# Attention with relative positions on one core: contexts split straight from PSUM, the split passes of Yh moved behind outputs, all of Yh's low parts on VectorE

**Trace summary.** The page is one execution under the profiler, slowest core; times in us unless marked ns, Lnnn a source line. Parts: engine busy times, 40 slices in busy tenths (PEclk is TensorE's granted clock), DMA queues, the critical chain, the costliest instruction groups (busy, mean ns, idle before and its releaser), DMA issues. The chain is left out here.

```text
span 2954.2 us, 119623 instructions
## 1 busy us (share of the span) xinstructions
PE 2606.3 (88%) x54900; PEld 2108.5 (71%) x54900; DVE 2057.1 (70%) x3094; ACT 1699.0 (58%) x2980; POOL 1415.4 (48%) x621
## 2 busy tenths in 40 slices
PE   1999998988998998998988998589899898989997
PEld 1778777777777777777777876466676767766674
DVE  5577677667667677667667665686777768677773
ACT  1565565565565565565556565466665656666563
POOL 2244244244244244244235242686767668576761
PEclk9999999999999999999999999699999999999999
DMA  2242442442343352442344343567767776777763
GB/s 96 74 124 67 113 115 67 123 105 67 96 122 76 98 130 67 106 121 67 95 110 113 92 109 91 132 178 211 182 190 205 189 206 175 214 189 199 188 167 108
DMA packets 448615, 382.35 MB, mean 129 GB/s; under 512 B 307312, under 2 KB 374128, under 8 KB 448112
## 3 DMA queue, kind: packets, MB, share of 16 engines
q1 hardware_dynamic: 429680, 341.14, 45.4%
q10 hardware_dynamic: 18432, 33.56, 3.1%
HBM read 205.79 MB, written 168.82 MB: 127 GB/s over the span
## 5 line engine op out<-in xcount | busy, mean ns | idle before, releaser
L808 POOL TENSOR_TENSOR k_f<-k_f,negmax 128x1024 f32<-128x1024 f32 x128 | 302.9, 2395 | 867.3 <-DVE negmax L773 867.3
L444 PE MATMUL bank<-w_hi,x_hi 128*128 128x256 f16 x2048 | 578.5, 282 | 25.3 <-POOL x_lo L792 23.5
L444 PE MATMUL bank<-w_lo,x_hi 128*128 128x256 f16 x2048 | 572.6, 280 | 3.9 <-issue 3.9
L444 PE MATMUL bank<-w_hi,x_lo 128*128 128x256 f16 x2048 | 571.9, 279 | 0.0
L1251 POOL TENSOR_TENSOR x_f<-x_f,ones 128x1024 f32<-128x1024 f32 x127 | 299.8, 2360 | 260.7 <-DMA x_f<-y_scratch 256.1
L718 DVE TENSOR_TENSOR v_lo<-bank,v_hi 128x256 f16<-128x256 f32 x512 | 214.4, 421 | 283.3 <-ACT v_hi L579 281.0
L1203 DVE TENSOR_TENSOR yb_lo<-x_f,yb_hi 64x1024 f16<-64x1024 f32 x192 | 361.5, 1883 | 43.2 <-ACT yb_hi L1117 41.3
L578 ACT ACTIVATE k_f<-bank 128x256 f32<-128x256 f32 x512 | 200.0, 391 | 323.4 <-PE bank L444 322.1
L444 PEld LDWEIGHTS bank<-w_hi,x_hi 128*128 128x128 f16 x2048 | 297.8, 145 | 33.9 <-issue 25.0
L1050 PE MATMUL bank<-q,rc_both 128*64 128x64 f16 x4096 | 270.9, 244 | 42.8 <-DVE sy_lo L1214 20.9
L502 PE MATMUL bank<-q_hi,rr_hi 128*64 128x64 f16 x4096 | 234.9, 203 | 81.2 <-DVE ybn L758 45.7
(11 more groups left out here) (149 smaller groups left out, 8336.8 us busy)
## 6 DMA issues: line engine op xcount, KB each, us to landing
y_scratch<-yst SPq DMA_DIRECT2D x256, 256.0 KB, 4.4
x_f<-y_scratch SPq DMA_DIRECT2D x256, 256.0 KB, 5.8
q<-q_scratch SPq DMA_DIRECT2D x256, 256.0 KB, 4.2
x_f<-x SPq DMA_DIRECT2D x64, 512.0 KB, 5.7
q_scratch<-q_hi SPq DMA_DIRECT2D x128, 256.0 KB
q_scratch<-q_lo SPq DMA_DIRECT2D x128, 256.0 KB
x_res<-x SPq DMA_DIRECT2D x128, 256.0 KB, 4.8
out<-x_res ACTq DMA_DIRECT2D x128, 256.0 KB, 3.8
```

Source lines behind the costliest of these rows:

```text
L444: mm = pe.matmul(outs, lhs[a], rhs[m], start=first and n == 0, stop=last and n == 2, **kw)
L808: pool.tensor_tensor(kk, kk, negmax[:, :].unsqueeze(1).to_broadcast([P, 8, P]), ALU.add).then_inc(shifted, 1)
```

**Starting point.**

- median of three runs: 2961.77 us
- profiled execution, its own time: 2955.94 us
- its span: 2954.2 us
- TensorE matmul busy: 2606.3 us (88%)
- VectorE busy: 2057.1 us (70%)
- ScalarE busy: 1699.0 us (58%)
- GpSimd busy: 1415.4 us (48%)
- low parts of Yh on VectorE (L1203), 192 of 64x1024: 361.5 us, mean 1883 ns
- low parts of Yh on GpSimd (L1265), in the stretch 2100:2700 us, 36: 86.1 us, mean 2392 ns
- normalising passes of GpSimd (L1251, L1254), 254 in all: 585.5 us

**Reference program.**

```python
qkv = einsum('bcxy,oc->boxy', group_norm(x), w_qkv); q, k, v = split(qkv)   # each (b*H, DK, m)
k = softmax(k, axis=-1)
context = einsum('ndm,nem->nde', k, v)
content_out = einsum('nde,ndm->nem', context, q)
Px, Py = rel_rows / rel_columns picked by i - x                  # relative positions
Sx = einsum('ndxy,xid->nixy', q4, Px)
Yh = einsum('nixy,neiy->nexy', Sx, v4)
Yh = (Yh - mean) * rsqrt(var + eps) * gamma + beta               # over n, x, y: all images
Sy = einsum('ndxy,yid->nixy', q4, Py)
rel_pos_out = einsum('nixy,nexi->nexy', Sy, Yh)
out = x + einsum('bcxy,oc->boxy', content_out + rel_pos_out, w_out) + b_out
```

**Patch.** The context is no longer scaled into an fp32 tile and split from there: VectorE multiplies the reciprocal by the factor once (a 128x1 operation), writes the high part from PSUM, and computes the low part from PSUM with one fused multiply and subtract for each half. In the second stage, no split piece stands behind an Sy item any more (the first pair's own start apart): the pieces of the next pair stand behind ro2 to ro7, and the last chunk's two pieces behind ro0 and ro1 of the pair that uses them. All eight low pieces of a pair are on VectorE (before: six there, two on GpSimd). GpSimd only normalises.

```diff
 def context_out(dve, t):
                 dve.reciprocal(cden[:, :], ctx_ps[:, P:P + 1]).then_inc(ctx_out, 1)
-                dve.wait_ge(ctx_out, t * 5 + 2)
+                dve.wait_ge(ctx_out, t * 6 + 2)
+                dve.tensor_scalar(cden[:, :], cden[:, :], factors[:, 0:1], None, ALU.mult).then_inc(ctx_out, 1)
+                dve.wait_ge(ctx_out, t * 6 + 3)
                 for g in range(2):
                     s = slice(g * 64, g * 64 + 64)
-                    dve.tensor_scalar(cst[s, :], ctx_ps[s, g * 64:g * 64 + 64], cden[s, 0:1], factors[s, 0:1],
-                                      ALU.mult, ALU.mult).then_inc(ctx_out, 1)
-                dve.wait_ge(ctx_out, t * 5 + 4)
-                dve.tensor_copy(cst_parts[:, 0, :], cst[:, :]).then_inc(ctx_out, 1)
-                dve.wait_ge(ctx_out, t * 5 + 5)
-                dve.tensor_tensor(cst_parts[:, 1, :], cst[:, :], cst_parts[:, 0, :], ALU.subtract).then_inc(ctx_out, 1)
+                    dve.tensor_scalar(cst_parts[s, 0, :], ctx_ps[s, g * 64:g * 64 + 64], cden[s, 0:1], None,
+                                      ALU.mult).then_inc(ctx_out, 1)
+                dve.wait_ge(ctx_out, t * 6 + 5)
+                for g in range(2):
+                    s = slice(g * 64, g * 64 + 64)
+                    dve.scalar_tensor_tensor(cst_parts[s, 1, :], ctx_ps[s, g * 64:g * 64 + 64], cden[s, 0:1],
+                                             cst_parts[s, 0, :], ALU.mult, ALU.subtract).then_inc(ctx_out, 1)
...
-        SPLITS = {("ro", 1): ((0, 0),), ("ro", 2): ((0, 1),), ("ro", 3): ((1, 0),), ("sy", 0): ((1, 1),),
-                  ("ro", 5): ((2, 0),), ("sy", 4): ((2, 1),), ("ro", 7): ((3, 0), (3, 1))}
-
-        LO_DVE = 2 * (YC - 1)
-
+        SPLITS = {("ro", 2): ((0, 0),), ("ro", 3): ((0, 1),), ("ro", 4): ((1, 0),), ("ro", 5): ((1, 1),),
+                  ("ro", 6): ((2, 0),), ("ro", 7): ((2, 1),)}
+        LAST_SPLIT = {("ro", 0): ((3, 0),), ("ro", 1): ((3, 1),)}
         def splits(b, order, kind, hp, i):
-            out = [(b * HP, 0, c, h) for c, h in FIRST_SPLITS.get((kind, i), ()) if order is first_turn2 and hp == 0]
-            done = hp if kind == "ro" else hp - 1
-            if kind != "pr" and done >= 0 and (order is not final_turn2 or done + 1 < HP):
-                out += [(b * HP + done + 1, done + 1, c, h) for c, h in SPLITS.get((kind, i), ())]
+            out = []
+            if order is first_turn2 and hp == 0:
+                out += [(b * HP, 0, c, h) for c, h in FIRST_SPLITS.get((kind, i), ())]
+            elif kind == "ro":
+                out += [(b * HP + hp, hp, c, h) for c, h in LAST_SPLIT.get((kind, i), ())]
+            if kind == "ro" and (order is not final_turn2 or hp + 1 < HP):
+                out += [(b * HP + hp + 1, (hp + 1) % HP, c, h) for c, h in SPLITS.get((kind, i), ())]
             return out
...
 SyncE, ahead of loading Yh of the pair after next
-                                    sp.wait_ge(yb_lo_done, (b * HP + (hp + 1)) * LO_DVE)
-                                    sp.wait_ge(yb_lo_pool, (b * HP + (hp + 1)) * 2)
+                                    sp.wait_ge(yb_lo_done, (b * HP + (hp + 1)) * (2 * YC))
...
 TensorE, ahead of each two of outputs
-                            if i < RO - 2:
-                                pe.wait_ge(yb_lo_done, t * LO_DVE + (i + 2))
-                            else:
-                                pe.wait_ge(yb_lo_pool, t * 2 + 2)
+                            pe.wait_ge(yb_lo_done, t * (2 * YC) + (i + 2))
...
 VectorE
                         for piece in splits(b, order, kind, hp, i):
-                            if piece[2] < YC - 1:
-                                split_piece(*piece)
+                            split_piece(*piece)
...
 GpSimd (split_last and its calls are gone)
                 for t in range(1, NT):
-                    b, hp = t // HP, t % HP
-
-                    normalise(b, hp, range(2))
-                    if t > 1:
-                        split_last(t - 1, (hp - 1) % HP, t * (2 * YC) + 4)
-                    normalise(b, hp, range(2, YC))
-                split_last(NT - 1, HP - 1, NT * (2 * YC))
+                    normalise(t // HP, t % HP, range(YC))
```

More of the change, by code:

```diff
@@ L273, in attention_kernel @@
             cden = sb("cden", [P, 1], F32, p1)
-            cst = sb("cst", [P, DK], F32, p1)
             cst_parts = sb("cst_parts", [P, 2, DK], F16, p1)
@@ L376, in store_context @@
                 def store_context(t):
-                    sp.wait_ge(ctx_out, t * 5 + 6)
+                    sp.wait_ge(ctx_out, t * 6 + 7)
                     sp.dma_start(c_dram[t].rearrange("k p e -> p k e"), cst_parts[:, :, :]).then_inc(ctx_st, 16)
@@ L460, in context_piece @@
                         pe.wait_ge(p_lo_b, t * 2 + 2)
-                        pe.wait_ge(ctx_out, t * 5 + 1)
+                        pe.wait_ge(ctx_out, t * 6 + 1)
                     for y2 in range(4 * piece, 4 * piece + 4):
@@ L952, in attention_kernel @@
             yb_lo_done = sem("yb_lo_done", p2)
-            yb_lo_pool = sem("yb_lo_pool", p2)
             out_st = [sem(f"out_st{s}", p2) for s in range(XS)]
@@ L1255, in normalise @@
                                            ALU.add).then_inc(y_norm, 1)
[L1257 to L1268, removed]
                 normalise(0, 0, range(DVE_NORM[0]))
@@ L1272, in _ @@
                 pool.sem_inc(y_norm, 2 * len(DVE_NORM))
-                split_last(0, 0, 2 * YC)
                 for t in range(1, NT):
-                    b, hp = t // HP, t % HP
-                    normalise(b, hp, range(2))
-                    if t > 1:
-                        split_last(t - 1, (hp - 1) % HP, t * (2 * YC) + 4)
-                    normalise(b, hp, range(2, YC))
-                split_last(NT - 1, HP - 1, NT * (2 * YC))
+                    normalise(t // HP, t % HP, range(YC))
 def kernel(x, L0_conv_w_qkv, L0_conv_w_out, L0_conv_b_out, L0_conv_rel_rows, L0_conv_rel_columns,
```

**Estimate beforehand.** TensorE was taken to bound most of the kernel, with VectorE holding it up at one point of every pair in each stage. 2962 - 35 (first stage) - 3 (second stage) gave about 2924 us, range 2900 to 2956.

**After the run.** Faster: a run takes 0.84% less time than it did.

| | before | after |
|---|---|---|
| median of five runs | 2964.66 us | 2939.48 us |
| profiled execution, its own time | 2955.94 us | 2939.48 us |
| span | 2954.2 us | 2937.7 us |
| VectorE busy | 2057.1 us | 2113.7 us |
| GpSimd busy | 1415.4 us | 1303.0 us |

The kernel after takes 0.9916 of the time before, 95% interval 0.9888 to 0.9944: 25 us less. On another chip it took 2935.1 us against 2957.0, ratio 0.9929 [0.9905, 0.9952].

The account below looks back on a forecast made before the run.

Parts of the forecast that it names:

- the first stage's term: First stage, TensorE's wait at sx0 for yh4's bank: 1.1 us less in each of 32 pairs, -35 us.
- the second stage's small sum: Second stage: +5 us for 16 pairs without projections, -8 us on entering the first of them, together -3 us.
- Its worse case: Two extra pieces stretch 16 VectorE-bound pairs, +59 us; no first-stage gain: 3020 us, or 2985 if half comes.
- the shorter context_out: VectorE ahead of yh4 in the first stage: two PSUM passes and a tiny multiply, about 1.9 us instead of 3.8.
- 1 us from each image: Entering the first pair without projections, sy4's piece no longer delays sy7: 1 us for each of 8 images or more, -8.
- VectorE's two extra pieces: Second stage, behind ro6 and ro7 where VectorE idles: +0.3 us for each of 16 pairs without projections, +5.
- roomy: Second stage: pairs with projections were said to have room on VectorE; no cost was counted there.
- The size of one piece: Second stage: each low piece on VectorE about 1.85 us, shortening somewhat with less of GpSimd beside it.

**Why the prediction was right in direction and wrong in two of its steps.**

The prediction was 2924 us with a range of 2900 to 2956, and 0.77 for faster by over 0.5%. Measured were 2939.5 us, 25 us less than before where 38 had been forecast. The direction and its main cause hold; the first stage's term (35 us) was sized too high, and the second stage's small sum (3 us) hides terms that missed. Its worse case has a wrong sum as well: 59 us more with half of the first stage's gain is about 3003 us, not 2985.

**The main cause of the gain is the shorter context_out.** With the contexts alone changed the kernel took 2937.4 us against 2955.4, 18 us less (ratio 0.9939 [0.9917, 0.9960]). VectorE's stretch over the context, which stands ahead of the statistics of Yh's item yh4, fell from 3.82 to 1.67 us, as predicted (3.8 to 1.9). The old subtraction took 2.31 to 2.33 us in 31 of 32 pairs and 0.22 us in the last, where GpSimd had nothing to do; an extra subtraction of the same shape in SBUF, put behind the new passes, took 2.1 us in 24 pairs and ended when a pass of GpSimd ended. The Trainium skill, page "SBUF — State Buffer", section "Who interferes with whom", says that a VectorE instruction with two SBUF inputs contends with a GpSimd instruction that reads SBUF, and one with at most one SBUF input outside the two-port modes does not; the trace agrees, since the new passes, which read the context from PSUM, took 275 to 293 ns in every pair.

**Where it fell short: not every wait that is seen is worth its length.** The prediction took 1.1 us from each of 32 pairs, because TensorE waited 31 times, 45.7 us in all, for Yh's statistics ahead of Sx. That step failed. The waits for the statistics fell by 30 us, to 15.5, but other waits at Sx grew by 10.5. In three pairs of four the first low part of Sx came 10.6 to 10.8 us behind the same mark, VectorE's copy of the column maxima, in both kernels. ScalarE must write the high part of Sx first. It waits for GpSimd's passes over k, which start at that mark, and then works without a break through exponentials, high parts of p and evictions of Yh; it began the high part 10.02 us behind the mark before and after. An earlier start of TensorE found it no readier.

What did move lies in the third pair of each image, where VectorE also splits the next image's x. There GpSimd stood idle for 2.08 us until VectorE had written that x, and 0.63 us after the change; the first low part of Sx came 1.4 us sooner, in each of the seven images that have a next one, and it did so in every kernel profiled with the new contexts. That is 10 us. The stretch as a whole shortened by 2.3 us (59.6 to 57.3), 16 us in all; that the rest is the clock is likely, not shown. TensorE ran at the lower of its two clock levels for 119 us of the first stage before, for 96 us after and for 96 us with the contexts alone. No run here changes the clock by itself. The fourth pairs were 1.2 us shorter too; why is not settled. The control is the kernel with the extra subtraction: it put 2.1 us back on VectorE in the other pairs and only 0.7 us in the third ones, kept GpSimd's idle time there at 0.63 us, and took 2926.9 us against 2957.0, no slower at all.

**The second stage as a whole hardly changed, because two effects nearly cancel.** The prediction took 3 us from it. From the last context's store to the end, three profiles with the old second stage took 1108, 1111 and 1112 us and two of the kernel after 1118 and 1112. By the times the kernel after stands at 0.9916 and 0.9929 where the contexts alone stand at 0.9939. The one reading says 0 to 10 us lost, the other 3 to 7 gained, and neither is clear of the spread between executions; what follows is about the terms inside.

The new places are worth more than was predicted: with them, and the last chunk still on GpSimd, the kernel took 2922.5 us against 2937.4 with the contexts alone, 15 us less (0.9896 [0.9867, 0.9925] against 0.9939 [0.9917, 0.9960]). The prediction had taken 1 us from each image where the first pair without projections is entered, 8 us. At that very wait they came: the waits for Sy's low parts in the second pairs fell from 12.0 us to 3.6. But the same outputs then waited 8.3 us for the low parts of the outputs before them, and in the third and fourth pairs the waits for Sy's low parts took 67 us where they had taken 54 (55 in a second profile of the kernel after).

The step that failed is that VectorE's two extra pieces would cost almost nothing, falling into idle time behind the pair's last outputs (0.3 us in each pair without projections, nothing in the others). At the old places, moving them from GpSimd to VectorE cost 12 us (2949.6 against 2937.4). At the new places the kernel after, at 0.9916 and 0.9929, lies 6 to 10 us above the one that kept GpSimd's share, at 0.9896; the intervals overlap. By the pair the pieces do fit: the pairs without projections kept their 21 and 25 us. But VectorE then works through both without a break (busy 56.34 of 56.90 us), and the debt falls due in the fourth pair, which the prediction had called roomy. The fourth pairs grew from 40.1 us to 43.3 (41.8 in a second profile; 40.2 and 40.3 in two other kernels with the old second stage). TensorE's waits there took 6.6 us a pair where they took 4.7 (5.6 in the second profile). Part of that is the low parts of the outputs, which the first projection needs: 11.6 us in seven fourth pairs where it was 3.3. TensorE was also at its lower clock level for 7.3 us a pair where it was 3.4; how the growth divides between the two is not shown.

Part was paid back at one point the prediction did not see. In the stage's first pair GpSimd had stood idle for 20.0 us until ScalarE had written the last chunk's high part. With the change it normalises on at once, and that pair fell from 48.8 to 38.0 us (40.3 in a second profile). Holding GpSimd back again gave 42.1 us, so its head start is worth at most 4 of those 11 us; with the new places and GpSimd's old share the pair took 44.3.

**The size of one piece was right:** the prediction took 1.85 us, and a low part took 1883 ns before and 1829 after, beside 1.2 us when GpSimd was idle. GpSimd's smaller share gave back only 54 ns of a piece, so eight pieces cost VectorE nearly a third more than six: 14.6 us a pair against 11.3.

**What to carry to other kernels.**

A wait of TensorE is worth its length only if the engine that takes its result is free sooner as well. Add up all waits at the same line, not one releaser's alone, and line up the same item in the two traces from a common mark, pair by pair, before multiplying a mean wait by its count. Keep small VectorE operations off two SBUF operands while GpSimd streams through SBUF, and read such an operation's duration together with GpSimd's row beside it. When an engine fills two stages of a period to the brim, look for the first place behind them where another engine needs its last result; work moved onto it is paid for there, and moving pieces to better places and moving more pieces onto the engine should be tried apart, since here the one gave 15 us and the other took 12 back at the old places and some 6 to 10, not clear of the spread, at the new ones.

**What the runs showed that was not expected.**

- The low part of the context, 64 elements a partition, took ten times as long beside GpSimd (2.31 us) as alone (0.22 us), and taking it from PSUM in two halves cost 0.60 us in all.
- The 1.4 us that the first stage did gain in each third pair ran over GpSimd: its wait for VectorE's part of x fell from 2.08 to 0.63 us.
- Adding 2.1 us of VectorE work to 24 of 32 pairs of the first stage cost nothing measurable (0.9905 [0.9876, 0.9933] with it, 0.9939 [0.9917, 0.9960] without, on two chips).
- A queue of GpSimd that stood for 20 us at the stage's start was worth at most 4 us.
